# Decoder layer on one core: the quantised end goes batch by batch with its four subtractions on VectorE

### What is the reference?

```python
# attention with a distance kernel; only keys after the query count
dist   = max(q_norm - 2 * q @ k.T + k_norm, 0)
scores = triu(exp(-gamma[h] * SCALE * dist), k=1)
x = layernorm(x + (scores @ v) @ Wo)
# context attention
scores = tril(ctx @ ctx.T)
x = layernorm(x + (x + scores @ x))
# fp8 linear: the scale needs the largest |x| of ALL four batches
def fake_quant_fp8(t):
    scale = 448.0 / max(max(abs(t)), 1e-12)
    return (t * scale).astype(float8_e4m3fn).astype(float32) / scale
out = layernorm(x + fake_quant_fp8(x) @ fake_quant_fp8(weight).T + bias)
```

### What was edited?

The four subtractions of the quantised end go to VectorE, each right behind its batch's `totals`, and batches 2 and 3 are begun only after the statistics of the batch two before. TensorE multiplies batch 0 ahead of the residual of batch 1, and so on, and gets ten more transposes whose results nobody reads (`idled`) ahead of the transpose of the maximum. In `last_norms` the statistics of the second normalisation's first two tiles are taken ahead of the rows 2 and 3 of the first normalisation, their rows are written ahead of the statistics of the other two tiles, and `largest(b, 0)` comes ahead of the last two rows.

```diff
@@ TensorE
             pe.wait_ge(staged, 2)
+            idled(10, z_ps)
             pe.wait_ge(amax_column, 1)
...
-                pe.wait_ge(*((x2_quant, 1), (x2_pool, 1), (x2_pool, 2), (x2_quant, 2))[b])
+                pe.wait_ge(x2_quant, b + 1)
...
             pe.wait_ge(quant, 1)
+            quantised(0)
             residual(1)
-            quantised(0)
+            quantised(1)
             pe.wait_ge(staged, 3)
             residual(2)
-            quantised(1)
+            quantised(2)
             pe.wait_ge(quant_parts, 4)
             pe.wait_ge(biased, past(B))
             residual(3)
-            quantised(2)
             quantised(3)
@@ VectorE, last_norms
+                dve.wait_ge(ac_mm, 1)
+                sums(3, s_ps[0][:].rearrange("p (t s) -> p s t", t=2)[:, 0:E, :])
                 dve.wait_ge(last_rstd_ready, 3)
                 for i in range(2):
                     rows_out(x1[:, 2 + i, :], y[:, 2 + i, :], 2, i)
-                for p in range(2):
-                    dve.wait_ge(ac_mm, p + 1)
-                    sums(3 + p, s_ps[p][:].rearrange("p (t s) -> p s t", t=2)[:, 0:E, :])
-                for p in range(2):
-                    dve.wait_ge(last_rstd_ready, 4 + p)
-                    for i in range(2):
-                        rows_out(x2[:, T * b + 2 * p + i, :], s_ps[p][:, i * S:i * S + E], 3 + p, i)
+                dve.wait_ge(last_rstd_ready, 4)
+                for i in range(2):
+                    rows_out(x2[:, T * b + i, :], s_ps[0][:, i * S:i * S + E], 3, i)
+                dve.wait_ge(ac_mm, 2)
+                sums(4, s_ps[1][:].rearrange("p (t s) -> p s t", t=2)[:, 0:E, :])
                 largest(b, 0)
+                dve.wait_ge(last_rstd_ready, 5)
+                for i in range(2):
+                    rows_out(x2[:, T * b + 2 + i, :], s_ps[1][:, i * S:i * S + E], 4, i)
                 largest(b, 1)
@@ VectorE, the quantised end
             magics(0)
             totals(0)
+            differences(0)
             magics(1)
-            differences(0)
-            magics(2)
-            magics(3)
             totals(1)
-            totals(2)
+            differences(1)
             row_statistics(0)
             row_statistics(1)
             row_variance(0, 2)
-            totals(3)
+            magics(2)
+            totals(2)
+            differences(2)
+            shifted(0)
             row_statistics(2)
-            shifted(0)
             row_statistics(3)
             row_variance(2, 2)
+            magics(3)
+            totals(3)
             differences(3)
+            shifted(1)
             row_statistics(4)
             row_statistics(5)
-            shifted(1)
             row_variance(4, 2)
             row_statistics(6)
             row_variance(6, 1)
+            shifted(2)
             row_statistics(7)
             row_variance(7, 1)
-            shifted(2)
             closing(PAIRS - 2)
             closing(PAIRS - 1)
@@ GpSimd
-            difference(1)
             row_rstds(0, 0, T)
-            difference(2)
             row_rstds(1, T, T)
```

More of the change, by code:

```diff
@@ L256, in decoder_layer @@
         x2_quant = sem("x2_quant")
-        x2_pool = sem("x2_pool")
         magic_set = sem("magic_set")
@@ L1702, in _ @@
             biased_x2(B - 1)
[L1704 to L1707, removed]
             def row_rstds(k, at, rows):
```

### What does the profiler show before the change?

One profiled execution on the slowest core, in us unless ns is written; L12 is line 12 of the kernel. 1 busy time (PEld: TensorE's weight loads), 2 busy tenths in 40 slices (PEclk: granted clock), 3 DMA queues, 4 the chain that ended last, 5 costly groups with the idle time before them and its releaser, 6 DMA issues.

```text
span 222.5 us, 4091 instructions
## 1 busy us (share of the span) xinstructions
PE 201.4 (91%) x1429; PEld 138.8 (62%) x1429; DVE 157.7 (71%) x257; ACT 142.0 (64%) x233; POOL 116.9 (53%) x200
## 2 busy tenths in 40 slices
PE   6999989997999999999999999999999999969730
PEld 6755666756586566656865575668666747754220
DVE  3766774368837978774587968844899646779992
ACT  3787966789477596656766976477782910175073
POOL 7900463226933347636443386365579486341960
PEclk9999979999999999999999999999999999988996
DMA  5629995998992048967960699399300000000037
GB/s 177 222 95 290 174 212 192 281 212 280 175 187 75 3 187 228 200 247 140 156 100 0 239 230 281 115 177 158 58 1 1 3 0 3 0 0 0 0 113 264
DMA packets 16130, 30.46 MB, mean 137 GB/s; under 512 B 1616, under 2 KB 9168, under 8 KB 14768
## 3 DMA queue, kind: packets, MB, share of 16 engines
q1 hardware_dynamic: 15568, 29.70, 53.6%
q10 hardware_dynamic: 544, 0.52, 0.7%
HBM read 16.65 MB, written 13.11 MB: 134 GB/s over the span
## 4 chain that ended last, share of the span: by engine, by line
PE 64%; DVE 14%; ACT 10%; issue 5%; POOL 5%; ACTq 0%; DVEq 0%; POOLq 0%
PE o_ps L599 12%; PE s_ps L555 7%; PE m_ps L425 7%; PE m_ps L613 5%; PE m_ps L656 4%; PE m_ps L510 4%; DVE e_sb L1173 3%; DVE y L1508 2%; POOL e_sb L1568 2%; ACT e_sb L936 2%; PE z_ps L555 2%; PE m_ps L544 2%; PE o_ps L756 2%; PE m_ps L548 2%; PE m_ps L549 2%
## 5 line engine op out<-in xcount | busy, mean ns | idle before, releaser
L1568 POOL TENSOR_SCALAR_AFFINE_SELECT e_sb<-e_sb 128x384 f32<-128x384 f32 x64 | 47.6, 743 | 64.4 <-DVE e_sb L1173 64.4
L1173 DVE TENSOR_SCALAR e_sb<-e_sb,clamp_hi,clamp_lo 128x1280 f32<-128x1280 f32 x64 | 60.4, 979 | 26.0 <-ACT e_sb L936 25.9
L928 ACT ACTIVATE e_sb<-s_ps 128x1024 f32<-128x1024 f32 x32 | 33.1, 1036 | 11.3 <-PE s_ps L555 11.0
L599 PE MATMUL o_ps<-e_sb,v_sb 128*32 128x128 f32 (+3 forms) x512 | 38.4, 436 | 0.8 <-POOL e_sb L1571 0.8
L936 ACT ACTIVATE e_sb<-s_ps 128x1024 f32<-128x1024 f32 x32 | 33.6, 1049 | 0.0
L555 PE MATMUL s_ps<-q_stack,k_stack 52*128 52x512 f32 (+2 forms) x192 | 27.8, 353 | 1.6 <-ACT e_sb L936 1.0
L599 PEld LDWEIGHTS o_ps<-e_sb,v_sb 128*32 128x32 f32 x512 | 15.0, 109 | 21.7 <-issue 16.5
L555 PEld LDWEIGHTS s_ps<-q_stack,k_stack 52*128 52x128 f32 x192 | 18.9, 184 | 12.1 <-issue 7.5
L1571 POOL TENSOR_SCALAR_AFFINE_SELECT e_sb<-e_sb 128x128 f32<-128x128 f32 x64 | 22.7, 355 | 0.0
L555 PE MATMUL z_ps<-q_stack,k_stack 52*128 52x256 f32 x64 | 21.0, 328 | 0.2 <-ACT e_sb L932 0.2
L932 ACT ACTIVATE e_sb<-z_ps 128x512 f32<-128x512 f32 x32 | 19.5, 610 | 0.0
(11 more groups left out here) (249 smaller groups left out, 422.7 us busy)
## 6 DMA issues: line engine op xcount, KB each, us to landing
piece_dram<-piece SPq DMA_DIRECT2D x14, 512.0 KB, 3.2
k_stack<-piece_dram SPq DMA_DIRECT2D x14, 384.0 KB, 5.6
q_stack<-piece_dram SPq DMA_DIRECT2D x14, 384.0 KB, 8.2
piece_dram<-piece SPq DMA_DIRECT2D x14, 256.0 KB, 2.9
x2b<-in_x SPq DMA_DIRECT2D x4, 512.0 KB, 6.2
c_in<-in_ctx SPq DMA_DIRECT2D x4, 512.0 KB, 7.5
out_x<-x2b SPq DMA_DIRECT2D x8, 256.0 KB, 2.1
k_stack<-n_piece SPq DMA_DIRECT2D x28, 8.0 KB
```

What stands on the lines that cost most here:

```text
L599: last = mm(o_ps[32 * q:32 * q + 32, 0:w], v_sb[:, j, head(n), :], e_sb[:, slot, KEY_AT[j]:KEY_AT[j] + w], start=(g % 2 == 0 and j == 3), ...
L928: act_fn(e_sb[:, slot:slot + 2, 0:S], s_ps[0][:].rearrange("p (h s) -> p h s", h=2), ACT.Exp).then_inc(exp_done, 1)
L1173: nc.vector.tensor_scalar(e, e, clamp_hi[:, head(h):head(h) + 1], clamp_lo[:, head(h):head(h) + 1], ALU.min, ALU.max).then_inc(clamped, 1)
L1568: g.affine_select(out=blocks, in_=blocks, compare_op=ALU.is_gt, fill=0.0, base=0, pattern=[[0, 3], [-1, P]], channel_multiplier=1)
```

### What were the times without the change?

| | us |
|---|---|
| median of the timed runs | 224.02 |
| profiled execution, its own time | 224.24 |
| its span in the profile | 222.5 |
| first `magics` starts | 199.86 |
| DVE busy, 202 to 204, 204 to 206, 206 to 208 | 2.00, 2.00, 1.97 |
| DVE busy, 208 to 210, 210 to 212, 212 to 214 | 2.00, 1.97, 2.00 |
| DVE busy, 214 to 216 | 1.97 |
| POOL on its two subtractions | 3.10 and 2.12 |

### What happened to the run time?

Change in run time: +0.98%.

The changed kernel takes 225.90 us, the median of 4 runs (224.58 to 227.74); the kernel before, beside it, takes 223.82 us (4 runs, 223.62 to 224.21). The ratio is 1.0098, with a 95% interval of 1.0052 to 1.0144: slower by about 1%, and by more than 0.3% at either end of the interval. The changed kernel scatters over 3.2 us, the one before over 0.6 us; with more runs this difference in scatter did not last (see the experiments).

A forecast was written before the change was run, and what follows sets the result against it. VectorE was taken to bound the kernel from the scale on. VectorE's +1.4 us, +1.7 with the late scale, and about -0.8 of output left gave +0.9 us: 225.0 us, range 223.7 to 226.6.

The forecast's parts named there:

- the scale: Ahead of the quantised end: the scale comes about 0.3 us later, as the idle transposes delay the transpose of the maximum.
- two subtractions: Quantised end: VectorE takes over two subtractions of 1.22 us each, +2.4 us.
- small steps no longer held up by GpSimd: Quantised end on VectorE: three shifts fall from 1.7 to about 0.45 us, a stretched variance by 0.5; -1.75 us.
- an order in which each step waits for the one before: Quantised end on VectorE: the new order of dependent steps adds about 0.75 us.
- output left over at the end: After the closing rows: ScalarE ends before VectorE, so about 0.8 of the 3.9 us of output goes.
- the reordered normalisations: Ahead of the scale: the second normalisation's first tiles fill VectorE's idle time; last maximum 0.45 us sooner.
- ten idle transposes: Ahead of the transpose of the maximum: at 0.136 us each they last to about 197.5, past its start at 197.23.
- the 0.53 clock of 198 to 200: TensorE's low clock at 198 to 200 us; the idle transposes should prevent it, but VectorE sets the pace behind it.
- the second fall of the clock: Danger before the residual of batch 3: TensorE idles some 2.4 us; if its clock falls, last statistics wait about 1.5 us.

The follow-up runs named there:

- TensorE kept busy: Changed kernel with the residual of batch 2 computed three times in place of once; 224.82 us against 223.73 for the kernel before, ratio 1.0065.

### Why the kernel became slower, and what the prediction had right and wrong

The kernel went from 223.82 to 225.90 us (ratio 1.0098, 4 runs of each); with 12 runs of the changed kernel and 23 of the one before, on another chip, it was 224.03 and 225.36 (ratio 1.0077). The main cause is VectorE's load in the quantised end, where it was already busy without a break: it was given two more subtractions of 128 x 1024, 1.22 us each, which GpSimd had done beside it. With those two alone put back on GpSimd, in the otherwise changed kernel, the time is 223.57 us, level with the 223.73 of the kernel before on the same chip. The load costs in two ways. Directly it makes VectorE's stretch from the first rounding constant to the last closing row 1.08 us longer (20.38 against 19.30 us, both with TensorE's granted clock at 1.00 up to its last product). And it lengthens TensorE's pauses, to 1.6 us ahead of the product of batch 2 and 2.3 us ahead of the residual of batch 3 (1.1 and 0.75 with the two subtractions back on GpSimd), and its granted clock fell from 1.00 to 0.50 there; with the residual of batch 2 computed three times, so that the pauses fell to none and 0.62 us and the clock stayed at 1.00, that stretch was 0.63 us shorter than in one profile of the changed kernel and 1.66 us shorter than in another.

The prediction was 225.0 us, with a range of 223.7 to 226.6 and a chance of 0.58 for slower by over 0.3%. The direction and the range held, the number partly by luck: the scale was put 0.39 us too late, and 0.26 us of waiting and 0.63 to 1.66 us of low clock were left out of the sum. Point by point, from the same starting point in both traces:

- The forecast said that VectorE bounds the end, and that its stretch there grows by 1.4 us with a warm TensorE: +2.4 for two subtractions, -1.75 for small steps no longer held up by GpSimd, +0.75 for an order in which each step waits for the one before. With TensorE kept busy it grew from 18.67 to 20.38, +1.71, of which 0.26 us are a wait for a root from GpSimd that had not been counted. The rest, 1.45, is the forecast. The four subtractions took 4.9 us in place of 2.4 for two. The small steps did as said: the three shifts fell from 1.7 to 0.5 us, the stretched variance from 0.77 to 0.23. The price of the order was not measured by itself; about 0.75 is what these leave of the 1.45.
- The forecast said that output left over at the end is 0.8 us less, since ScalarE's banks are shifted ahead of the last statistics. It went from 3.97 to 3.20 us: right. ScalarE's last row ends 0.71 us ahead of VectorE's (219.49 and 220.20), where it ended 0.05 behind it (218.58 and 218.53).
- The forecast said that the reordered normalisations bring the maximum 0.45 us sooner but ten idle transposes make the scale 0.3 us later than before. The first half was right: without those transposes the quantised end begins 0.47 us sooner. The second half was mis-sized. It took the ten to be done 2.5 us after the eight transposes of batch 2 had started; they were done after 2.13 us, since the first starts 0.98 us after the eight do and all ten hold TensorE for 1.15. So they cost 0.38 us and not 0.75, and the scale came 0.09 us sooner than before.
- The forecast held that the idle transposes keep TensorE off the 0.53 clock of 198 to 200, and that VectorE, which sets the pace there, has no use for it. The clock there was 1.00. But so it was without them: with the maximum sooner TensorE paused 0.65 us, in place of 1.12. They gained nothing in either trace.
- The step that failed is the weight given to the second fall of the clock. The forecast named it, a pause of some 2.4 us ahead of the residual of batch 3 and about 1.5 us of waiting, but as a danger outside its sum. The pause came, at 2.27 us. All three profiles of kernels that pause for 2.3 us ahead of that residual had it: 0.89 and 1.92 us of waiting in the changed kernel, 0.62 us in the one without idle transposes. Counted in at any of these, the sum would have been nearer to the median of 225.90, 0.9 us above the predicted one.

Worked out from the first profiles of both kernels, and from the one with TensorE kept busy to part the clock from the rest, the sum is: scale -0.09, VectorE's stretch +1.71 and the low clock +0.63, output left over -0.77, together +1.48 us. The span grew by 0.9 only, as the profiled execution of the changed kernel was 0.58 us ahead when it came to the part that is compared. The timed medians differ by 2.08 us in the first comparison and by 1.33 in the larger one. The second profile of the changed kernel has +2.51, through the clock alone.

The rest of the change costs nothing that can be measured: in the new order with two subtractions on GpSimd VectorE's stretch is 0.63 us longer than before, the output left over 0.82 shorter, and the scale 0.09 sooner, -0.28 us in all (timed ratio 1.0005, 0.9964 to 1.0046). The shorter end goes with the banks of ScalarE being shifted one step earlier; all profiles with that step moved have 3.15 to 3.22 us of output left over and the two without 3.89 and 3.97, but no run moved it alone.

How TensorE's clock behaves is told by the Trainium skill too: "TensorE: Matmul & The Clock Gate", section "HAM oscillation — how this bites in real kernels", describes kernels whose pauses between bursts send the clock down, so that each next burst starts at the low level. The second profile of the changed kernel agrees: the residual of batch 3 begins at the low level, behind a pause, and takes 3.78 us, against 1.98 at full clock. The first does not in full: there it began at 1.00 behind the same pause and the clock fell midway (2.75 us). How much of this lies on the path is not the clock's to say: with the quantised end as before, the same low clock stood behind a pause of 2.27 us, and VectorE's stretch was 18.66 us, as if it had not fallen.

What stays open: the timed medians of the changed kernel and of the one with TensorE kept busy, on one chip, are 225.36 and 225.01 us with overlapping intervals, so the price of the clock is read from traces, not settled by times. How often an execution pays 0.63 us and how often 1.66 is not known either.

### What carries over to other kernels?

Before an engine without idle time is given work from one that has some, weigh what it takes over against what it gets back, even where it does that work faster: here 2.4 us of subtractions on VectorE bought back 1.4 us of hold-ups (0.75 and 0.69 on two variances) and the stretch grew by 1.1. When work is added to the bounding engine, look also at what waits for it: longer pauses of TensorE came here with a lower clock, and what that cost differed between two executions of one program (0.63 and 1.66 us). Scatter over a few runs is no guide to it: the kernel before scattered over 0.6 us in 4 runs and over 3.1 us in 31. And filler that is to keep a clock up should stand where the low clock is waited for; ten transposes ahead of the scale cost 0.38 us there and left the pause that mattered open, while repeated matmuls ahead of that pause took the wait away.

### What did the runs show of the hardware that had not been expected?

A subtraction on GpSimd with the VectorE steps beside it, in the kernel before:

```profile
209.22 2.12 POOL L1707 TENSOR_TENSOR e_sb<-e_sb 128x1024 bf16<-128x1024 f32 x1
209.38 0.68 DVE L1508 BATCH_NORM_STATS2 y<-s_ps 128x6 f32<-128x512 f32 x1
...
209.98 1.38 DVE L1518 SCALAR_TENSOR_TENSOR shift<-y,row_rstd 128x4 f32<-128x4 f32 x1
```

- GpSimd's subtraction held up some VectorE steps to its very end and left others alone. In the run with two subtractions on GpSimd, a variance of 4 numbers per partition took 0.98 us instead of 0.23 and ended at 206.13, GpSimd at 206.11; in the kernel before, a shift took 1.38 us instead of 0.15 and ended at 211.36, GpSimd at 211.34. Statistics that read PSUM kept their 0.68 us beside it. The Trainium skill has a rule for this in "SBUF — State Buffer", section "Who interferes with whom": one of the two engines holds a pair of ports they share for a whole instruction, and the other waits for it in full. These traces agree.
- TensorE's clock did not always fall in the pause itself. In the changed kernel's first profile it fell in the middle of the residual that followed (1.00 until about 214, the residual from 212.86 on), in the second before it had begun (0.83 for 210 to 212, then 0.50). The residual took 2.75 and 3.78 us. So the same program with the same pauses (1.61 and 2.27 or 2.26 us) had two prices.
